# A fused graph and transformer layer: the groups of edges start behind three tiles, and eight weight units move from GpSimd to ScalarE and VectorE

**Profiler page.** How to read it: one execution, slowest core, us unless ns; L and a number is a source line. 1 busy time by engine, 2 the same in 40 slices (tenths; PEclk the granted TensorE clock), 3 DMA queues, 4 the chain that set the end, 5 groups by cost and what they waited for, 6 DMA issues and landing times.

```text
span 1668.2 us, 26396 instructions
## 1 busy us (share of the span) xinstructions
PE 1573.5 (94%) x9714; PEld 1368.4 (82%) x9714; DVE 1076.5 (65%) x1665; ACT 877.2 (53%) x1737; POOL 880.9 (53%) x763
## 2 busy tenths in 40 slices
PE   4888999899999999999999999999999997899998
PEld 2567877688899999988789997879999986678877
DVE  7998727731788888730488884068888885844333
ACT  6994313420788888721277772168888873301100
POOL 3020225144678787543668764466878695632431
PEclk9999999899999999999999999999999998899999
DMA  4000022333111111061233313302111220110112
GB/s 103 20 27 2 26 83 61 128 136 69 32 32 32 32 37 39 20 230 40 55 63 63 75 69 113 75 10 53 32 32 32 53 73 19 39 38 26 50 33 66
DMA packets 37544, 92.40 MB, mean 55 GB/s; under 512 B 6895, under 2 KB 9413, under 8 KB 36784
## 3 DMA queue, kind: packets, MB, share of 16 engines
q1 hardware_dynamic: 37421, 90.78, 20.2%
HBM read 46.19 MB, written 13.86 MB: 36 GB/s over the span
## 4 chain that ended last, share of the span: by engine, by line
PE 76%; DVE 9%; POOL 6%; ACT 4%; issue 3%; DMA 1%; DVEq 1%; SPq 0%; POOLq 0%; ACTq 0%
PE ps L1195 13%; PE ps L1174 12%; PE ps L853 11%; PE ps L854 11%; PE ps L855 11%; PE ps L1159 6%; PE ps L1160 6%; POOL F L706 1%; ACT F L1372 1%; PE ps L1211 1%; PE ps L1117 1%; PE ps L1118 1%; DVE F L1815 1%; PE ps L1052 1%; PE ps L1058 1%
## 5 line engine op out<-in xcount | busy, mean ns | idle before, releaser
L2053 DVE TENSOR_REDUCE TB<-ps 125x1 f32<-125x1250 f32 (+4 forms) x240 | 299.4, 1262 | 110.0 <-PE ps L1160 88.6
L653 POOL TENSOR_TENSOR w_hi<-w_raw,zero 128x512 fp32r<-128x512 f32 x95 | 107.3, 1129 | 492.1 <-PE ps L855 285.9
L1372 ACT ACTIVATE F<-ps,TB 125x1250 f32<-125x1250 f32 (+4 forms) x240 | 275.7, 1156 | 90.0 <-DVE TB L2053 90.0
L1195 PE MATMUL ps<-R 125*128 125x252 f32 (+1 forms) x2080 | 288.9, 286 | 2.3 <-DVE F L2105 2.3
L2062 DVE TENSOR_TENSOR R<-ps,R 125x500 fp32r<-125x500 f32 (+3 forms) x482 | 274.8, 618 | 12.7 <-ACT R L1389 12.6
L1174 PE MATMUL ps<-ident,F 125*125 125x125 f32 x2040 | 259.2, 274 | 8.3 <-ACT F L1372 7.2
L1389 ACT ACTIVATE R<-ps 125x500 fp32r<-125x500 f32 (+3 forms) x482 | 235.1, 547 | 46.6 <-PE ps L1174 45.2
L1195 PEld LDWEIGHTS ps<-R 125*128 125x128 f32 x2080 | 256.1, 189 | 2.6 <-DVE R L2062 1.6
L1174 PEld LDWEIGHTS ps<-ident,F 125*125 125x125 f32 x2040 | 238.9, 189 | 11.8 <-ACT F L1372 11.5
L1159 PE MATMUL ps<-R 128*125 128x512 f32 (+5 forms) x624 | 226.6, 364 | 5.1 <-DVE R L2062 4.1
L853 PE MATMUL ps<-R,w_hi 128*128 128x512 f32 (+3 forms) x576 | 211.0, 366 | 6.5 <-DVE R L2007 3.3
(11 more groups left out here) (223 smaller groups left out, 2599.8 us busy)
## 6 DMA issues: line engine op xcount, KB each, us to landing
R<-F SPq DMA_DIRECT2D x96, 312.5 KB, 5.2
w_raw<-in_weights SPq DMA_DIRECT2D x91, 256.0 KB, 2.7
F<-in_weights SPq DMA_DIRECT2D x3, 1024.0 KB, 9.5
zt_d<-F SPq DMA_DIRECT2D x1, 2500.0 KB, 17.0
F<-zt_d SPq DMA_DIRECT2D x1, 2500.0 KB, 9.0
xt_d<-F SPq DMA_DIRECT2D x4, 625.0 KB, 3.4
qc_d<-F SPq DMA_DIRECT2D x4, 625.0 KB, 6.4
F<-xt_d SPq DMA_DIRECT2D x1, 2500.0 KB, 10.0
```

The lines of the kernel that those rows point to most:

```text
L653: return eng.tensor_tensor(to, a, zero[0:to.shape[0], :].to_broadcast(list(to.shape)), ALU.add)
L1195: ins = eng.matmul(ps[:, pair_bank(m), to:to + width], VS[h % 2][:, c, :], probs(K, m, p, offset, width), start=start and p == 0, stop=sto ...
L1372: ins = eng.activation(PW[0:P, n % 2, P * first:P * first + P * blocks], flat(n % 2)[0:P, at:at + P * blocks], ACT.Exp, bias=ngm[0:P, 2 * ...
L2053: ins = eng.tensor_reduce(out=ngm[0:P, 2 * (n % 2) + part:2 * (n % 2) + part + 1], in_=flat(n % 2)[0:P, at:at + P * blocks], op=ALU.max, a ...
```

**Timings so far.**

| what | us |
|---|---|
| median of three runs (range) | 1671.31 (1670.85 to 1675.88) |
| profiled execution: own time, span | 1670.02, 1668.2 |
| span: busy PE, DVE, ACT, POOL | 94%, 65%, 53%, 53% |
| opening loop: first one-hot rows of VectorE start | 28.84 |
| opening loop: last group added | 141.83 |
| first gathering product behind it | 144.74 |
| 60 to 70: busy PE, DVE, ACT, POOL; DVE instructions | 8.94, 9.85, 8.90, 0.00; 32 |
| 80 to 90: the same | 8.71, 9.69, 9.80, 4.79; 23 |
| 90 to 100: the same | 7.61, 10.00, 9.23, 6.15; 22 |
| 110 to 120: the same | 9.26, 10.00, 9.46, 0.00; 31 |

**Computes.**

```python
def sage_conv(x, W_l, b_l, W_r):                 # 1250 nodes, 512 features, 41250 sorted edges
    agg = segment_sum(x[src], dst, 1250)
    cnt = segment_sum(ones, dst, 1250)
    return (agg / maximum(cnt, 1)[:, None]) @ W_l.T + b_l + x @ W_r.T

def gnn(x):
    h = relu(sage_conv(x, W1_l, b1, W1_r))
    return sage_conv(h, W2_l, b2, W2_r)

x = x + gnn(layernorm(x))
x = x + ffn(layernorm(x))    # router, two routed attentions, cross attention, MLP: not touched here
```

**Patch.** Three tiles instead of six are normalised ahead of the loop, the others inside it, one at every second group. The least and greatest targets reach all partitions through a product with ones on TensorE (a diagonal matrix that VectorE makes, copied out by ScalarE) and no longer through memory. Weight units 0 to 7 are rounded by ScalarE and their remainders made by VectorE, at groups 0 to 3, 40, 44, 47 and 50 (VectorE one group later for the last four); GpSimd starts at unit 8. The bias of the twelve pieces is added by ScalarE. In 15 groups from 38 on, every third, VectorE makes all four columns of one-hot rows. GpSimd clears half of the matrix that ScalarE cleared, and ScalarE's table for the square root is loaded first.

```diff
 X_LOADS = [(0, 2), (2, 4), (4, 8), (9, 10)]
-EARLY = 6
+EARLY = 3
+def shared_before(g):
+    return g - sum(1 for a in ALONE if a < g)
...
 EIGHT, LAST_TWO = slice(0, P * (NT - 2)), slice(P * (NT - 2), T)
+ALONE = list(range(38, NG, 3))
 PARTS = [(0, 120), (120, P)]
+UNIT_ROUNDED = {0: 0, 1: 1, 2: 2, 3: 3, 40: 4, 44: 5, 47: 6, 50: 7}
 NQ = 4
...
 ROWB = dict(g1=0, g2=1, vs=2, vt=2 + NEXP, vc=2 + 2 * NEXP, uc=3 + 2 * NEXP, m2=4 + 2 * NEXP, us=5 + 2 * NEXP)
+def piece_end(n):
+    return KC * NT + -(-(KC * n + KC) * (NG - 1 - KC * NT) // (KC * NPC)) - 1
...
         mm2 = eview(1875, 6, EQ)
+        ends_by = eview(750, 2 * EC, EQ).rearrange("p (m j q) -> p m j q", m=2, j=EJ)
         dbc = eview(1882, 2 * EP, P).rearrange("p (m c) -> p m c", m=2)
...
         top = tb[0:1, 1430:1432]
+        lo_x = (tb[0:P, 1432:1432 + EA * len(ALONE)].bitcast(BF16)
+                .rearrange("p (g c u) -> p g c u", c=EA, u=2))
         highest, ten = eview(2546, NG, P), eview(2630, NG, P)
...
         deg_d = nc.dram_tensor("deg_d", [NT, P], F32, kind="Internal").ap()
-        mm_d = nc.dram_tensor("mm_d", [2, EC], F32, kind="Internal").ap()
         x1_d = nc.dram_tensor("x1_d", [NT, P, D], F32, kind="Internal").ap()
...
         pj = {n: Sems(sem, "prod_" + n, names) for n, names in
-              dict(g="ps a v", qk="a", v="ps v", u="a v t", uc="ps v", m1="a v t", m2="ps a v").items()}
+              dict(g="ps a v t", qk="a", v="ps v", u="a v t", uc="ps v", m1="a v t", m2="ps a v").items()}
         A = Sems(sem, "att", "qin0 qin1 cut scores negmax exp tr hi lo top pv inv ihi ilo bc bot post norm")
...
         ag = [Sems(sem, f"agg{n}", names) for n, names in enumerate(("hi lo pe cnt dv", "hi lo pe dv"))]
-        e = Sems(sem, "edge", "in_ lk tr mm mmd base flags ev")
+        e = Sems(sem, "edge", "in_ lk tr mm base flags ev")
         key_ready, lo_sq, lo_ready, oh_used, at_zero, at_added = (
...
             load_units(0, 2, G0)
-            eng.wait_ge(e.mm, 2)
-            eng.dma_start(mm_d.rearrange("m (q j) -> q m j", j=EJ), mm2.rearrange("q (m j) -> q m j", m=2)
-                          ).then_inc(e.mmd, 16)
-            eng.wait_ge(e.mmd, 16)
-            for m in range(2):
-                eng.dma_start(dbc[:, m, 0:EC], mm_d[m:m + 1, :].to_broadcast([P, EC])).then_inc(e.mmd, 16)
             eng.wait_ge(ln0.tr, 1)
...
             eng.memset(dbc[:, 1, EC:EP], -1.0).then_inc(const_ok, 1)
+            eng.memset(ones_sq, 1.0).then_inc(const_ok, 1)
             eng.memset(F[0:P, 10160:12700], 0.0).then_inc(at_zero, 1)
-            eng.memset(ones_sq, 1.0).then_inc(at_zero, 1)
+            eng.wait_ge(e.lk, 4)
+            for lo in (5080, 7620):
+                eng.memset(F[0:P, lo:lo + 2540], 0.0).then_inc(at_zero, 1)
...
-            eng.wait_ge(const_ok, 12)
-            cut_units(0, 8)
+            eng.wait_ge(const_ok, 13)
             eng.wait_ge(deg.sum, 3)
+            eng.wait_ge(w_split, 16)
             cut_units(8, UNIT["qs"])
...
                     eng.wait_ge(w_split, 2 * (UNIT["g1r"] + m) + 2)
-                    eng.wait_ge(pj["g"].v, NT + n - 1)
+                    if n < 2:
+                        eng.wait_ge(pj["g"].v, NT + n - 1)
+                    else:
+                        eng.wait_ge(pj["g"].t, n - 1)
                 wk = slice(128 * k, 128 * k + 128)
...
-                eng.wait_ge(lo_ready, g + 1)
+                if g not in ALONE:
+                    eng.wait_ge(lo_ready, shared_before(g) + 1)
                 eng.wait_ge(key_ready, g + 1)
...
             ins.then_inc(e.tr, 1)
+            eng.wait_ge(const_ok, 13)
+            eng.wait_ge(e.mm, 2)
+            for m in range(2):
+                ins = eng.matmul(ps[0:P, 6 + m, 0:EC], ones_sq[0:EQ, 0:P],
+                                 ends_by[:, m, :, :].rearrange("p j q -> p (j q)"), start=True, stop=True)
+            ins.then_inc(e.tr, 1)
             for i in range(EARLY - 1):
...
                 i, k = g // KC, g % KC
+                if g == 0:
+                    eng.wait_ge(e.ev, 4)
                 if i < NT:
...
-            for part in range(4):
+            eng.activation(rt[:, 6:7], zero[:], ACT.Sqrt, bias=eps_t[:])
+            for part in range(2):
                 zeros(part)
...
                 deviation(ln0, i % 2, i)
+                if i == 0:
+                    eng.wait_ge(e.tr, 2)
+                    for m in range(2):
+                        eng.activation(dbc[:, m, 0:EC].rearrange("p (q j) -> p j q", j=EJ),
+                                       ps[0:P, 6 + m, 0:EC].rearrange("p (j q) -> p j q", j=EJ), ACT.Copy
+                                       ).then_inc(e.ev, 1)
                 if i:
...
-                if g >= 2:
-                    eng.wait_ge(lo_ready, g - 1)
+                n = shared_before(g)
+                if n >= 2:
+                    eng.wait_ge(lo_ready, n - 1)
                 for c in range(EA):
-                    ins = eng.activation(sq_lo[:, g % 2, c, :], iota_b[:, 0:128], ACT.Square,
+                    ins = eng.activation(sq_lo[:, n % 2, c, :], iota_b[:, 0:128], ACT.Square,
                                          bias=loT[:, EG * g + c:EG * g + c + 1])
...
-                eng.wait_ge(lo_sq, g + 1)
+                n = shared_before(g)
+                eng.wait_ge(lo_sq, n + 1)
                 if g >= RING:
...
                 eng.activation(oh_lo[:, g % RING, 0:EA, :].rearrange("p g c -> p (g c)"),
-                               sq_lo[:, g % 2, :, :].rearrange("p g c -> p (g c)"), ACT.Relu,
+                               sq_lo[:, n % 2, :, :].rearrange("p g c -> p (g c)"), ACT.Relu,
                                bias=ones[0:P, 0:1], scale=-1.0).then_inc(lo_ready, 1)
-            eng.wait_ge(const_ok, 12)
+            def plus_bias(n):
+                m, (lo, count) = n // len(DCH), DCH[n % len(DCH)]
+                if n == 0:
+                    eng.wait_ge(small_in, 80)
+                eng.wait_ge(pj["g"].ps, NT + n + 1)
+                eng.activation(RT[:, m, lo:lo + count], ps[:, pair_bank(n), 0:count], ACT.Identity,
+                               bias=b1g[:, m:m + 1], scale=1.0).then_inc(pj["g"].t, 1)
+            def unit_hi(u):
+                eng.wait_ge(w_in[u % 2], 16 * (u // 2 + 1))
+                if u >= 4:
+                    eng.wait_ge(w_used, u - 3)
+                if u:
+                    eng.wait_ge(w_split, 2 * u)
+                eng.activation(w_hi[:, u % 4, :], w_raw[:, u % 2, :], ACT.Copy).then_inc(w_split, 1)
+            pieces = 0
+            eng.wait_ge(const_ok, 13)
             squares(0)
             for g in range(NG):
-                if g + 1 < NG:
+                if g + 1 < NG and g + 1 not in ALONE:
                     squares(g + 1)
-                one_hots(g)
+                if g not in ALONE:
+                    one_hots(g)
+                if g in UNIT_ROUNDED:
+                    unit_hi(UNIT_ROUNDED[g])
                 for i in range(EARLY, NT + 1):
...
                     rows_hi(pj["g"], 0, i, i + 1, pair_bank)
+                while pieces < NPC and piece_end(pieces) < g - 1:
+                    plus_bias(pieces)
+                    pieces += 1
+            while pieces < NPC:
+                plus_bias(pieces)
+                pieces += 1
             eng.wait_ge(at_added, NG)
...
             link(eng.tensor_reduce(out=mm2[:, 0:3], in_=d3, op=ALU.min, axis=AX.X))
-            eng.tensor_reduce(out=mm2[:, 3:6], in_=d3, op=ALU.max, axis=AX.X).then_inc(e.mm, 1)
+            link(eng.tensor_reduce(out=mm2[:, 3:6], in_=d3, op=ALU.max, axis=AX.X))
+            eng.wait_ge(const_ok, 6)
+            for m in range(2):
+                ins = eng.tensor_tensor(ends_by[:, m, :, :],
+                                        mm2[:, 3 * m:3 * m + 3].unsqueeze(2).to_broadcast([EQ, EJ, EQ]),
+                                        ident[0:EQ, 0:EQ].unsqueeze(1).to_broadcast([EQ, EJ, EQ]), ALU.mult)
+            ins.then_inc(e.mm, 1)
...
-            eng.wait_ge(const_ok, 12)
+            eng.wait_ge(const_ok, 13)
             eng.wait_ge(e.ev, 2)
...
                 eng.tensor_scalar(lo_b[:, :, :, u], lo4[:, :, EA:EG], -1.0, None, ALU.mult).then_inc(e.base, 1)
-            eng.wait_ge(e.mmd, 48)
+                eng.tensor_scalar(lo_x[:, :, :, u], lo4[:, ALONE[0]::3, 0:EA], -1.0, None, ALU.mult
+                                  ).then_inc(e.base, 1)
+            eng.wait_ge(e.ev, 4)
             four = dbc.rearrange("p m (g c) -> p m g c", c=EG)
...
                                   pairs(iota_b[:, 0:128], 128, EG - EA), each(lo_b[:, g, :, :], 128), ALU.is_equal)
+                if g in ALONE:
+                    eng.tensor_tensor(oh_lo[:, g % RING, 0:EA, :].rearrange("p g (c u) -> p g c u", u=2),
+                                      pairs(iota_b[:, 0:128], 128, EA), each(lo_x[:, ALONE.index(g), :, :], 128),
+                                      ALU.is_equal)
```

(31 more changed lines are left out.)

**Effect.** New time over old: 0.9921, so faster.

The changed kernel takes 1659.43 us (median of five runs, 1657.69 to 1663.47) against 1673.33 us of the kernel before beside it: ratio 0.9921, 95% interval 0.9905 to 0.9938. Its profiled span is 1658.3 us (before 1668.2 us). The first gathering product, the first work behind the loop, starts at 135.70 us instead of 144.74 us: 9.04 us of the span's 9.9 us are won up to there.

A forecast was written before the change was run, and what follows sets the result against it. The prediction took the loop over 83 groups, with VectorE and in its middle ScalarE almost never idle, to set the path. Terms -10.8 + 6.4 + 2.4 - 1.9 - 6.6 - 5 + 4.2 + 2.4 = -8.9, about 9.3 expected: 1662 us, range 1657.5 to 1667.5.

The forecast's parts named there:

- sum over the opening: All terms up to the end of the loop over 83 groups added together: -8.9 us, raised to about 9.3 us expected.
- additional comparisons: Second half of the loop: VectorE gains 15 comparisons at 0.28 us, adding 4.2 us.
- early subtractions of weights: Inside the loop's first part: four subtractions of weights on VectorE at about 0.6 us each, giving back 2.4 us.
- The loop opens 10.8 us earlier: Ahead of the loop: targets through TensorE, three tiles and shorter preparation open it near 18 instead of 28.84 us, -10.8 us.
- three tile steps: Inside the loop: three tile steps at 2.14 us, moved there from ahead of it, give back 6.4 us.
- The loop opens near 18 us: Start: targets there near 12.5 us, three tiles done near 14.5 us, then about 3 us of preparation without GpSimd.
- disturbed first groups: First groups of the loop: GpSimd's disturbance (1.06 against 0.28 us for one comparison) goes, about -1.9 us.
- Some 5 us of slow comparisons: Second half of the loop: VectorE's comparisons slowed while GpSimd cuts units 4 to 7 go, some -5 us.
- bias -6.6: Second half: VectorE loses twelve bias additions of 0.64 us, 7.6 us, of which about 6.6 us count as issues overlap.
- Part of the steps falls where ScalarE sets the pace: Inside the loop: some steps cost VectorE no time there, so about 9.3 us is expected instead of 8.9 us.
- The rival, ScalarE falling behind: In the loop: ScalarE, waiting for pieces and weights, delays each Relu over 0.2 us; 1677 us; chance of slower 0.06.

**Why the prediction of 1662 us held, and which of its steps did not.**

The measured outcome is 1659.43 us against 1673.33 us, 0.79% faster; the forecast was 1662 us, range 1657.5 to 1667.5 us, with 0.8 for faster. Its sum over the opening, 8.9 us, stands against 9.04 us measured. The mechanism, VectorE's time up to the end of the loop, was right, but so close a sum is in part luck: the loop opened 1.2 us earlier than forecast and the additional comparisons cost 1.2 us less, while the early subtractions of weights cost 1.0 us more and the end of the loop 0.8 us that no term held.

**The main cause.** VectorE sets the pace up to the end of the opening loop (busy all of each 10 us from 60 to 120 us), and its time there shrank by 9.04 us: the first gathering product, the first work behind the loop, starts at 135.70 instead of 144.74 us. Three parts of the change carry this. GpSimd no longer cuts weight units 4 to 7 beside VectorE: with those back on GpSimd the gathering started 3.66 us later. ScalarE instead of VectorE adds the bias, and VectorE makes 15 groups alone in exchange: with that undone, 3.52 us later, of which some 1.5 us are waits for a fuller ScalarE. The order ahead of the loop leaves VectorE less idle: with six tiles and the road through memory back, 3.56 us later. The three do not add up to 9.04 us, as each is taken with the others in place. Moving weight units 0 to 3 as well wins little: in the kernel with six tiles and the road through memory back, where they stay moved, the loop opens 2.0 us earlier than in the kernel before (26.83 against 28.84 us), and by group 18 only 0.5 us of that is left (60.91 against 61.38 us).

**"The loop opens 10.8 us earlier, of which three tile steps give back 6.4 us."** The direction and the price of a step were right. With six tiles ahead of the loop and all else as in the changed kernel, the loop opened 6.74 us later and the gathering started only 0.37 us later: a tile step costs VectorE 2.14 us on either side of the opening. So the early opening is no gain in itself. What counts is the idle time: with the targets sent through memory, VectorE idled 10.27 us behind three tiles and 3.59 us behind six, and the gathering started 9.5 us later than in the changed kernel and 3.2 us later than with six tiles and TensorE. Three tiles and the road over TensorE must come together, and three tiles with the road through memory took 1672.60 us, no faster than before.

**"The loop opens near 18 us."** It opened at 16.84 us, 12.0 us earlier. The preparation of the first groups' numbers on VectorE was forecast at 3 us without GpSimd beside it; it took 2.0 us (14.83 to 16.84 us; before 24.88 to 28.84 us). The forecast also did not name that ScalarE must be free early for the first root: with all clearing back on ScalarE and the table loaded late, VectorE waited 2.68 us and the gathering started 2.48 us later.

**The four early subtractions of weights and the disturbed first groups (+2.4 and -1.9 us).** From its first comparison to group 18 the loop gave back 8.0 us, where the terms for that stretch, three tile steps, four subtractions and the disturbance by GpSimd (+6.4, +2.4 and -1.9), make 6.9 us. The disturbance was sized right: in the kernel before, the first comparisons of groups 0 and 1 held the next instruction up for 0.98 and 1.27 us instead of 0.20, 1.85 us too much. The second of them there:

```profile
30.31 1.35 DVE L1813 TENSOR_TENSOR F<-TB 125x256 bf16<-125x256 bf16 x1
```

The term that was mis-sized is the subtractions. At 0.61 us each they would be 2.4 us; with the waits around them they cost 3.4 us. Up to the next instruction the four take 3.1 us, and VectorE comes to them 0.4 us late in all. The second, for instance, starts at 19.07 us, when ScalarE has just rounded its unit (18.42 to 19.04 us), and behind the third VectorE stands idle before it can add a group's result:

```profile
22.56 0.69 DVE L1893 TENSOR_TENSOR w_lo<-w_raw,w_hi 128x512 fp32r<-128x512 f32 x1
23.59 0.37 DVE L1903 TENSOR_TENSOR F<-ps,F 125x200 f32 x1 [0.34 <-issue]
```

**"Some 5 us of slow comparisons", the bias and the additional comparisons.** From group 36 to the first gathering product 5.1 us were won; the forecast's terms for it, bias -6.6, slow comparisons beside GpSimd -5, 15 additional comparisons +4.2 and four subtractions +2.4, make -5.0 us. The slow comparisons were sized right: in groups 36 to 45 of the kernel before, the comparisons held VectorE up for 5.05 us more than in the changed kernel, apart from the additional ones. The additional comparisons were mis-sized: they were charged with their duration, 0.28 us each, 4.2 us; by the distance to the next instruction they cost 0.20 us each, 3.0 us. And the end of the loop lost 0.8 us that no term held: the stretch from the last comparison of keys to the first gathering product is 6.39 us long, 5.59 us before. With the bias back on VectorE and no group made alone it was 5.58 us, so this loss belongs to that part. The timeline of the changed kernel shows TensorE with its last piece ahead of the last group:

```profile
131.57 0.61 ACT L1532 ACTIVATE F<-ps,rt 128x416 f32<-128x416 f32 x1 [1.45 <-PE ps L866]
...
131.84 0.50 PE L1103 MATMUL ps<-F 125*128 125x200 bf16 x4 [0.30 <-PE ps L866]
132.48 0.37 DVE L1903 TENSOR_TENSOR F<-ps,F 125x200 f32 x1 [1.62 <-PE ps L1103]
```

VectorE waited 1.62 us for that group; in the kernel before it waited 0.26 us there.

**"Part of the steps falls where ScalarE sets the pace."** With this the forecast raised its sum from 8.9 to 9.3 us, and no run shows it for a tile step. Between groups 18 and 36, ScalarE is busy up to 98% (9.83 of 10 us at 70 to 80 us), but the spacing of the groups is VectorE's: between groups 21 and 33 three groups take 2.88 us, or 3.48 us when a tile's remainder falls between them, to 0.01 us the same in all eight kernels. What the traces show of it is one wait: in the kernel before, VectorE stood 0.31 us for ScalarE's rounding of a tile's product at 85 us, and in the changed kernel it does not.

**The rival, ScalarE falling behind (1677 us).** The forecast's way to end slower was that ScalarE, waiting for TensorE's pieces and for weights, delays each group. It did not come about: ScalarE waited 11.6 us for pieces (7.1 and 4.5 us by shape), but from group 36 to the last comparison of keys VectorE lost only 0.25 us to waits.

**What stays open.** The medians differ by 13.9 us, of which the opening explains 9.04 us; in the two profiled executions the part behind it differs by only 0.9 us (1523.5 and 1522.6 us). The granted clock of TensorE has a part in the rest. Three of the changed kernel's five runs (1657.69 to 1659.43 us) had a mean granted clock of 0.990, which none of the 32 runs of the kernel before beside the experiments reached (0.982 to 0.988). The other two, at 0.985 and 0.986, took 1663.47 and 1660.09 us, and the kernel before at these two means 1670.88 to 1674.87 us, on average 1673.3 us: 11.6 us apart. All six kernels with a part put back, too, are slower than the changed kernel's median by 0.4 to 3.7 us more than the start of their gathering explains, so that median looks some 2 us favoured, an estimate from these differences. Why its runs had the higher clock was not found, and neither was the cause of the remaining 2.5 us. The clock does not explain the part behind the opening by itself: that part, the same instructions in every kernel here, took 1519.9 us with 37.9 us of it at 1.2 GHz, 1522.3 us with 34.1 us and 1526.4 us with 47.8 us.

**What to carry to other kernels.**

Where one engine sets the pace of a loop, moving its work from ahead of the loop to the inside wins only the idle time that it fills: count that engine's idle and disturbed time, not the time at which the loop opens. Price an instruction that is added to a full engine by the distance to the next one (0.20 us here), not by its duration (0.28 us). And look for the other engine whose work stretches the full one's rows: taking it off may be worth as much as taking off the work itself.

**What the runs showed of the hardware that was not expected.**

GpSimd's tensor instructions hold some instructions of VectorE up and others not. Beside them the comparisons took 1.10 and 1.41 us instead of 0.28 and 0.57 us, the addition with one input in PSUM took its 0.35 us, and GpSimd's clearing, which only writes, cost nothing: two products of VectorE with both inputs in SBUF took 0.91 us beside it and 0.92 us with ScalarE clearing instead. The Trainium skill, "SBUF — State Buffer", section "Who interferes with whom", says that a VectorE instruction with two SBUF inputs contends with a GpSimd instruction that reads SBUF, and not with one that only writes it; the traces agree with both halves by these numbers. Two SBUF inputs are not the only case here: in the kernel before, the scaling of a tile, with one tensor as input, took 0.91 and 0.92 us beside GpSimd's cutting of weights and 0.55 us without it.

A store of 2.6 KB to memory took 8.97 us and the way back to 125 partitions, two transfers of 161 KB, 7.53 us, while the opening's loads kept the DMA engines busy (79% from 8 to 17 us, 63% from 17 to 25 us). Two diagonal products on VectorE (0.91 us), four matmul records (2.55 us) and two copies (1.06 us) did the same.
